# A fused attention and mixture-of-experts kernel: lead of the row maxima from eight to twelve units, first three batches handed over in quarters

## The chip, the cores and the metric

The kernel runs on one core of one Trainium2 chip. The metric is the device time of one execution in microseconds (us), as the median of several runs. TensorE (PE in the profile) does matrix products, VectorE (DVE), ScalarE (ACT) and GpSimd (POOL) work on elements, and SyncE (SP) issues most DMAs. The clock of TensorE is granted by the chip at one of two levels, 1.2 or 2.4 GHz (0.50 and 1.00 in the profile).

## What is computed

Sixteen batches of 512 tokens with 128 features go through a layer norm and an attention with 16 heads of width 8, then through a layer norm and a mixture of eight experts, of which each token takes the best two. Everything is fp32.

```python
result = layernorm(x) @ w_qkv                       # (16, 512, 384): q, k, v, 16 heads of 8
scores = einsum('bnqd,bnkd->bnqk', q, k) / sqrt(128)
ctx = einsum('bnqk,bnkd->bnqd', softmax(scores), v)
x = x + ctx                                         # heads side by side
x = x + moe(layernorm(x))                           # top 2 of 8 experts, silu(gate) * up, down
```

The softmax subtracts the maximum over the keys from each row of scores. That maximum is what this change is about.

## The kernel before

**Two passes over the scores.** For each batch the kernel computes the scores twice. The first pass has queries on the partitions: an operation "max" takes a pair of heads and a tile of 128 queries, so there are `OPS` = 32 operations in a batch. Each is two matmuls into one of two buffers of `pair_ps` (`score_for_max`, L1096 to L1110) and one reduction over 512 keys on VectorE that gives `neg_max` (`take_max`, L723 to L731). The second pass has keys on the partitions (`score`, L1112 to L1121), as the product with v wants it. There ScalarE's exponential (L1044) can't subtract a maximum that differs from column to column, so the maximum goes in as two more rows of the contraction: q's rows have 48 rows of split bf16 parts of q (`STACK`) and 2 rows (`SHIFTS`) with the upper and lower part of the negative maximum. Those face rows of ones in k.

**The hand-over of the maxima.** In before it is done for each half of a batch (16 operations, 4 pairs of heads). It has five steps: GpSimd splits `neg_max` into two bf16 parts (L653 to L663), TensorE transposes them into a slot of the ring (`fill_side`, kind `maxT`, L1079 to L1085), ScalarE copies them to `maxT` (L966 to L970), and SyncE writes them to a scratch in device memory, waits for that, and loads them as rows of q (`load_shift`, L471 to L480). The first score of the half waits for these loads (L1116).

**Units.** Work goes in units: 16 in a batch (`UNITS`), each with four score matmuls (s0 to s3), four exponentials, and a weighing (w: the product of the unit before with v, eight matmul instructions into `pv_ps`). Every engine runs its own instructions in order, and the orders are all drawn from one table, `ORDER` (L51 to L68), one line for a unit, which `jobs()` (L86 to L111) plays batch after batch, from two batches ahead of the first. The words: m0 and m1 are max operations; take and turn bring a finished group of heads out; stats, x, q, k, v are the preparation of a later batch (its statistics, transpose and projections), maxT0 and maxT1 the transposes of the two halves, and a word with "out" in front the copy on ScalarE. A minus behind a word says that it belongs to the unit before.

**The lead.** `LEAD` is 12: the max operations in unit g are those of the scores of unit g + 12, two a unit. So ahead of unit 0 there are 24 operations. The first half of batch 0 is transposed at unit -3, split by GpSimd at unit -4, and loaded by SyncE at unit -2 (`T_SPLIT`, L118, `T_SHIFT`, L122).

**Buffers and waits.** `ring_ps` has three slots for scores and side jobs (`wait_slot`, L359), `pair_ps` two for maxima and turned contexts (`wait_pair`, L383). A matmul of an operation waits until the one two before it is reduced.

**GpSimd and SyncE.** In a unit GpSimd does the statistics, then the split of maxima, then q's split (four operations of a whole batch's q, L565 to L579), then k's. SyncE does load_x, `load_shift`, the writes of q's and k's parts (`put`, L441), the loads of the row tiles (`load_rows`, L453, eight of 192 KB a batch), the load of `x_all`, and weights. q of batch 1 is split at unit -9, k of batch 1 at unit -4, their writes at -7 and -2, its rows loaded at -2 and 0. Of batch 0 the first two pairs of heads are loaded by themselves.

From unit 230 on the expert phase starts beside the last batches (`expert_slot`); its order hangs on the unit numbers.

Of the kernel before, what the change touches and what calls it, by code (L numbers as in the profile page):

```python
# [12 lines left out]
def attention_moe_kernel(  # L13
# [36 lines left out]
    LEAD = 12  # L50
# [27 lines left out]

    SLOTS, FIRST, LATE, EARLY = E * B, -56, 0, 2
# [6 lines left out]
    def jobs():  # L86

        for period in range(-2, B + 1):
            for line, u, name in JOBS:
# [5 lines left out]
                if name[0] == "s" and name[1:].isdigit() and 0 <= g < UNITS * B:  # L95
                    yield "score", g // UNITS, GH * (g % UNITS) + int(name[1:])
                elif name[0] == "m" and name[1:].isdigit() and 0 <= g + LEAD < UNITS * B:
                    yield "max", (g + LEAD) // UNITS, 2 * ((g + LEAD) % UNITS) + int(name[1:])
                elif name == "w" and 0 <= g - 1 < UNITS * B:
                    yield "weigh", (g - 1) // UNITS, (g - 1) % UNITS  # L100
                elif name[:4] in ("take", "turn"):
                    grp = int(name[4:])
                    b = (g - NT * (grp + 1)) // UNITS
                    if 0 <= b < B:
                        yield name[:4], b, grp
                elif name in BATCH_OF or name[:3] == "out":
# [11 lines left out]
    T_SPLIT = tuple(unit_of(f"maxT{half}") - 1 for half in range(2))  # L118
# [3 lines left out]
    T_SHIFT = tuple(unit_of(f"maxT{half}") + 1 for half in range(2))  # L122
# [27 lines left out]
    max_scratch = nc.dram_tensor("max_scratch", (2, 2, SHIFTS, 2, HALF * S), BF16, kind="Internal").ap()  # L150
    route_scratch = nc.dram_tensor("route_scratch", (2, 2, E, NT, 128), FP32, kind="Internal").ap()

    with ExitStack() as whole:
# [29 lines left out]
        with ExitStack() as one:  # L183
# [38 lines left out]
            max_split = sb("max_split", [128, 2, SHIFTS, 2 * HALF * NT], BF16, one)  # L222
# [136 lines left out]
            def wait_slot(pe, job):  # L359
# [13 lines left out]
                elif kind == "v":  # L373
                    pe.wait_ge(v_done, b + 1)
                else:
                    pe.wait_ge(maxT_done, 2 * b + k + 1)
# [58 lines left out]
            def _(sp):  # L435
# [35 lines left out]
                def load_shift(b, half):  # L471

                    sp.wait_ge(maxT_done, 2 * b + half + 1)
                    sp.dma_start(max_scratch[b % 2, half].rearrange("j r (x c) -> (j r x) c", c=128),
                                 maxT[:, half]).then_inc(max_written, 16)
                    sp.wait_ge(max_written, 16 * (2 * b + half + 1))
                    sp.wait_ge(max_rows_in, 32 * (2 * b + half))
                    for r in range(2):
                        sp.dma_start(q_rows[b % 2][64 * r + STACK:64 * r + ROWS, half * HALF:(half + 1) * HALF, :],
                                     max_scratch[b % 2, half, :, r]).then_inc(max_rows_in, 16)  # L480
# [39 lines left out]
                for g in range(BEGIN, END):  # L520
# [3 lines left out]
                    for half in range(2):  # L524
                        b = batch_at(g, T_SHIFT[half])
                        if b is not None:
                            load_shift(b, half)
# [34 lines left out]
            def _(pool):  # L562
# [65 lines left out]
                for g in range(BEGIN, END):  # L628
# [24 lines left out]
                    for half in range(2):  # L653
                        b = batch_at(g, T_SPLIT[half])
                        if b is not None:
                            pool.wait_ge(pair_taken, pair_at["max", b, OPS // 2 * (half + 1) - 1] + 1)
                            if b > 0:
                                pool.wait_ge(maxT_ready, 2 * b + half - 1)
                            nc.gpsimd.tensor_copy(max_split[:, half, 0], neg_max[:, half].rearrange("q r p t -> q (r p t)")  # L659
                                                  ).then_inc(max_hi_done, 1)  # L660
                            pool.wait_ge(max_hi_done, 2 * b + half + 1)
                            nc.gpsimd.tensor_tensor(max_split[:, half, 1], neg_max[:, half].rearrange("q r p t -> q (r p t)"),
                                                    max_split[:, half, 0], ALU.subtract).then_inc(max_split_done, 1)  # L663
# [28 lines left out]
            def _(dve):  # L692
# [30 lines left out]
                def take_max(b, n):  # L723
# [4 lines left out]
                    if k == 0 and b > 0:  # L728
                        dve.wait_ge(max_split_done, 2 * (b - 1) + half + 1)
# [183 lines left out]
            def _(act):  # L913
# [8 lines left out]
                def take_side(kind, b, k):  # L922
# [43 lines left out]
                    if kind == "maxT":  # L966
                        act.wait_ge(maxT_ready, 2 * b + k + 1)
                        if b > 0:
                            act.wait_ge(max_written, 16 * (2 * b + k - 1))
                        nc.scalar.copy(maxT[:, k], where[0:64, 0:64].bitcast(BF16)).then_inc(maxT_done, 1)  # L970
# [85 lines left out]
            def _(pe):  # L1056
                def fill_side(kind, b, k):
# [21 lines left out]
                    if kind == "maxT":  # L1079
                        pe.wait_ge(max_split_done, 2 * b + k + 1)  # L1080
# [3 lines left out]
                        nc.tensor.transpose(where[0:64, 0:64].bitcast(BF16), max_split[:, k].rearrange("q j n -> q (j n)"),  # L1084
# [27 lines left out]
                def score(b, u, j):  # L1112
# [3 lines left out]
                    if u % (UNITS // 2) == 0 and j == 0:  # L1116
                        pe.wait_ge(max_rows_in, 32 * (2 * b + u // (UNITS // 2) + 1))
# [145 lines left out]
```

## Time and profile before

| | us |
|---|---|
| runs (three) | 1063.42, 1063.41, 1057.99; median 1063.41 |
| profiled execution, its time | 1063.82 |
| profiled execution, its span | 1062.0 |
| TensorE busy in the span | 1012.0 |
| VectorE busy | 919.9 |
| ScalarE busy | 804.1 |
| GpSimd busy | 414.6 |

The span begins and ends with the program's instructions, and 1.8 us of the time lie around it. "Busy" is time in which an instruction ran, also where it overlaps with the next. Weight loads of TensorE (PEld) run beside its matmuls. A reduction of maxima takes 1220 ns, but the next starts before it is quite over, so that rows of several give the spacing.

### The profile page before, as it was taken

How to read it: one execution, taken by the hardware profiler on the slowest of the kernel's cores; microseconds unless marked ns; L12 is line 12 of the kernel's file. 1: busy time of each engine (PE TensorE's matmuls, PEld its weight loads, DVE VectorE, ACT ScalarE, POOL GpSimd, SP SyncE). 2: the span in 40 equal slices, each digit the busy share in tenths (PEclk: the TensorE clock that was granted, in tenths of full speed). 3: DMA queues.
4: the chain of work that ended last, by engine and by line, in shares of the span. 5: the costliest groups of instructions: out<-in, count | busy, mean ns of one | idle time of the engine just before them, and what ended most of it. 6: DMA issues, size and time to landing. Idle time of an engine off the chain costs nothing.

```text
span 1062.0 us, 18732 instructions
## 1 busy us (share of the span) xinstructions
PE 1012.0 (95%) x6056; PEld 446.0 (42%) x6056; DVE 919.9 (87%) x1436; ACT 804.1 (76%) x1553; POOL 414.6 (39%) x511
## 2 busy tenths in 40 slices
PE   3699999999999999999999999989899999999998
PEld 1123222222222222223222222223487788788786
DVE  3989999999999999999999998995588889877875
ACT  2078888888888888888888888777567766766654
POOL 5232232653223323323233331002266656655564
PEclk8589999999999999999999999999799999999999
DMA  5353562542534516335255252300431441343250
GB/s 134 79 100 78 126 127 62 108 86 62 111 81 92 111 40 129 84 65 113 61 111 93 51 106 74 55 13 2 160 137 45 179 170 45 146 170 115 77 179 20
DMA packets 72337, 100.84 MB, mean 95 GB/s; under 512 B 9712, under 2 KB 61680, under 8 KB 70192
## 3 DMA queue, kind: packets, MB, share of 16 engines
q1 hardware_dynamic: 71536, 98.93, 37.0%
q8 instruction: 48, 0.79, 0.3%
q10 hardware_dynamic: 704, 0.72, 0.2%
q14 instruction: 49, 0.40, 0.1%
HBM read 69.47 MB, written 30.15 MB: 94 GB/s over the span
## 4 chain that ended last, share of the span: by engine, by line
PE 77%; DVE 17%; issue 3%; ACT 1%; DMA 1%; SPq 0%; POOL 0%; ACTq 0%; DVEq 0%; POOLq 0%
PE pv_ps L1132 20%; PE ring_ps L1120 14%; DVE neg_max L730 13%; PE pair_ps L1107 9%; PE ring_ps L1139 4%; PE ring_ps L1141 4%; PE ring_ps L1140 4%; PE pair_ps L1092 3%; PE pv_ps L1212 3%; PE pv_ps L1214 3%; PE pv_ps L1213 3%; PE ring_ps L1069 2%; PE ring_ps L1072 2%; PE ring_ps L1076 2%; PE pair_ps L1139 1%
## 5 line engine op out<-in xcount | busy, mean ns | idle before, releaser
L730 DVE TENSOR_REDUCE neg_max<-pair_ps 128x2 f32<-128x1024 f32 x512 | 598.9, 1220 | 35.4 <-PE pair_ps L1107 32.7
L1044 ACT ACTIVATE probs<-ring_ps 128x512 f32<-128x512 f32 x1024 | 538.1, 603 | 92.5 <-PE ring_ps L1120 80.0
L1120 PE MATMUL ring_ps<-rows_all 50*128 50x512 bf16 x1024 | 281.0, 387 | 3.7 <-ACT probs L1044 1.5
L1132 PE MATMUL pv_ps<-probs,v_all 128*32 128x512 f32 x2048 | 277.4, 614 | 0.8 <-ACT ctxT L920 0.2
L1107 PE MATMUL pair_ps<-rows_all 48*128 48x512 bf16 x1024 | 231.2, 394 | 26.6 <-DVE neg_max L730 14.6
L1120 PEld LDWEIGHTS ring_ps<-rows_all 50*128 50x128 bf16 x1024 | 72.5, 94 | 271.1 <-ACT probs L1044 206.9
L601 POOL TENSOR_TENSOR gate_wgt<-gate_act,rows_all 128x512 f32<-128x512 f32 x88 | 113.5, 1292 | 107.0 <-ACT gate_act L999 106.9
L1107 PEld LDWEIGHTS pair_ps<-rows_all 48*128 48x128 bf16 x1024 | 52.2, 94 | 130.7 <-DVE neg_max L730 70.2
L659 POOL CAST max_split<-neg_max 128x32 bf16<-128x32 f32 x32 | 6.7, 209 | 254.5 <-DVE neg_max L730 254.5
L999 ACT ACTIVATE gate_act<-ring_ps 128x512 f32<-128x512 f32 x128 | 77.2, 603 | 12.4 <-PE ring_ps L1141 12.1
L1139 PE MATMUL ring_ps<-xnT_hi,w_gu_hi 128*128 128x512 f32 x192 | 80.7, 420 | 0.6 <-DVE hidden_lo L876 0.6
L1141 PE MATMUL ring_ps<-xnT_hi,w_gu_lo 128*128 128x512 f32 x192 | 75.9, 395 | 0.0
L1140 PE MATMUL ring_ps<-xnT_lo,w_gu_hi 128*128 128x512 f32 x192 | 75.8, 395 | 0.0
L1132 PEld LDWEIGHTS pv_ps<-probs,v_all 128*32 128x32 f32 x2048 | 40.9, 108 | 76.8 <-issue 70.4
L993 ACT CAST hidden_hi<-ring_ps 128x512 fp32r<-128x512 f32 x64 | 37.6, 588 | 46.7 <-DVE ring_ps L881 46.7
L993 ACT CAST hidden_hi<-pair_ps 128x512 fp32r<-128x512 f32 x64 | 37.7, 588 | 40.0 <-DVE pair_ps L881 40.0
L601 POOL TENSOR_TENSOR gate_wgt<-gate_act,v_all 128x512 f32<-128x512 f32 x40 | 51.6, 1292 | 35.5 <-ACT gate_act L999 35.5
L876 DVE TENSOR_TENSOR hidden_lo<-pair_ps,hidden_hi 128x512 fp32r<-128x512 f32 x64 | 44.1, 689 | 17.5 <-ACT hidden_hi L993 15.6
L876 DVE TENSOR_TENSOR hidden_lo<-ring_ps,hidden_hi 128x512 fp32r<-128x512 f32 x64 | 44.1, 689 | 13.5 <-ACT hidden_hi L993 11.9
L632 POOL TENSOR_SCALAR ln_var<-ln_mv 128x4 f32<-128x4 f32 x16 | 3.7, 233 | 123.6 <-DVE ln_mv L705 123.6
L1212 PE MATMUL pv_ps<-hidden_hi,w_down_hi 128*128 128x512 f32 x128 | 50.8, 397 | 1.1 <-DVE hidden_lo L876 1.0
L881 DVE TENSOR_TENSOR pair_ps<-pair_ps,gate_wgt 128x512 f32<-128x512 f32 x64 | 44.4, 694 | 7.4 <-PE pair_ps L1141 7.0
(125 smaller groups left out, 1281.6 us busy)
## 6 DMA issues: line engine op xcount, KB each, us to landing
rows_all<-route_scratch SPq DMA_DIRECT2D x11, 1536.0 KB, 10.9
q_scratch<-q_split SPq DMA_DIRECT2D x96, 128.0 KB, 2.4
rows_all<-q_scratch SPq DMA_DIRECT2D x62, 192.0 KB, 5.4
rows_all<-k_scratch SPq DMA_DIRECT2D x62, 192.0 KB, 6.0
k_scratch<-k_split SPq DMA_DIRECT2D x92, 128.0 KB, 2.4
v_all<-route_scratch SPq DMA_DIRECT2D x5, 1536.0 KB, 8.6
rows_all<-route_scratch SPq DMA_DIRECT2D x11, 512.0 KB, 7.5
xin<-n_L_attn_embeddings_dram SPq DMA_DIRECT2D x16, 256.0 KB, 8.0
```

The lines of the kernel that those rows point to most:

```text
L601: nc.gpsimd.tensor_tensor(gate_wgt[:, m % 2], gate_act[:, m % 2], route_all[b % RRING][:, e], ALU.mult).then_inc(gate_wgt_done, 1)
L730: nc.vector.reduce_max(neg_max[:, half, :, pair, t], pair_of(("max", b, n)), AX.X, negate=True).then_inc(pair_taken, 1)
L876: nc.vector.tensor_tensor(hidden_lo[:, m % HRING], up_ps[m % 2], hidden_hi[:, m % HRING].bitcast(FP32), ALU.subtract).then_inc(hidden_lo_d ...
L999: nc.scalar.activation(gate_act[:, m % 2], gate_ps[m % 2], ACT.Silu).then_inc(gate_act_done, 1)
L1044: nc.scalar.activation(probs[:, g % 2, k % GH], slot(("score", b, k)), ACT.Exp, scale=SCALE).then_inc(probs_done, 1)
L1107: last = nc.tensor.matmul(pair_of(("max", b, n))[:, r], q_rows[b % 2][rows, half * HALF + pair, t * 128:(t + 1) * 128], k_rows[b % 2][rows ...
L1120: nc.tensor.matmul(slot(("score", b, GH * u + j)), k_rows[b % 2][rows, pair, t * 128:(t + 1) * 128], q_rows[b % 2][rows, pair, :], start=T ...
L1132: last = nc.tensor.matmul(pv_ps[32 * j:32 * j + 32, :], v_ext[b % 2][:, t, GH * grp + j], probs[:, u % 2, j], start=t == 0, stop=t == NT - 1)
L1139: nc.tensor.matmul(where, w_gu_hi[:, e, columns], x_hi, start=True, stop=False)
L1140: nc.tensor.matmul(where, w_gu_hi[:, e, columns], x_lo, start=False, stop=False)
L1141: return nc.tensor.matmul(where, w_gu_lo[:, e, columns], x_hi, start=False, stop=True)
L1212: nc.tensor.matmul(y_ps, w_down_hi[:, e], hidden_hi[:, m % HRING], start=e == 0, stop=False)
```

## The change

`LEAD` stays 12 as the final value, and a new constant `AHEAD` = 8 says how many units of operations are done ahead of unit 0. A table `ops_at` says which operations stand at each place: two in each of the units -12 to -5, none in units -4 to -1, two in each unit from 0 on, and a third in each of the units 2, 6, 10, 14, 22, 26, 30 and 38 (`MORE_AT`), directly behind the second. From unit 39 on the operations stand where they stood.

The maxima of batches 0, 1 and 2 are handed over in quarters of 8 operations (`QUARTERED`), those of the others in halves as before. For a quarter, the transpose and ScalarE's copy stand behind s1 of the unit that is two after the one with its last operation (`turn_unit`): for batch 0 in units -7, -3, 5 and 8, for batch 1 in 12, 16, 19 and 23, for batch 2 in 27, 30, 34 and 38. GpSimd's split stands two units ahead of it, ahead of q's and k's splits of that unit, and SyncE's write and loads in the unit of the transpose, ahead of its writes of q and k and its row loads. So quarter 0 is split at unit -9, ahead of q's split of batch 1, and quarter 1 at unit -5, ahead of k's. A score in the first three batches waits, at the start of each quarter, for that quarter's loads. The layout of `max_split`, of the scratch and of the loads is changed so that a quarter is contiguous on 32 partitions of `maxT`. The waits count pieces (`piece_at`) in place of halves.

```diff
-    LEAD = 12
+    LEAD, AHEAD = 12, 8
+    QUARTERED = 3
+    MORE_AT = (2, 6, 10, 14, 22, 26, 30, 38)
...
+    ops_at, n = {}, 0
+    for g in range(-LEAD, UNITS * B):
+        for i in range(2):
+            count = (1 if g < AHEAD - LEAD or g >= 0 else 0) + (1 if i == 1 and g in MORE_AT else 0)
+            ops_at[g, i] = range(n, min(n + count, OPS * B))
+            n = ops_at[g, i].stop
+    unit_of_op = {n: g for (g, i), ns in ops_at.items() for n in ns}
+
+    def pieces(b):
+
+        return 4 if b < QUARTERED else 2
+
+    piece_at = {piece: n for n, piece in enumerate((b, k) for b in range(B) for k in range(pieces(b)))}
+    turn_unit = {(b, k): unit_of_op[OPS * b + OPS // 4 * (k + 1) - 1] + 2 for b in range(QUARTERED) for k in range(4)}
...
-                elif name[0] == "m" and name[1:].isdigit() and 0 <= g + LEAD < UNITS * B:
-                    yield "max", (g + LEAD) // UNITS, 2 * ((g + LEAD) % UNITS) + int(name[1:])
+                if name == "s1":
+                    for (b, k), when in turn_unit.items():
+                        if when == g:
+                            yield "outmaxT", b, k
+                            yield "maxT", b, k
+                if name[0] == "m" and name[1:].isdigit():
+                    for n in ops_at.get((g, int(name[1:])), ()):
+                        yield "max", n // OPS, n % OPS
...
-    T_SPLIT = tuple(unit_of(f"maxT{half}") - 1 for half in range(2))
+    split_unit = {(b, k): turn_unit[b, k] - 2 if b < QUARTERED else UNITS * b + unit_of(f"maxT{k}") - 1 for b, k in piece_at}
+    shift_unit = {(b, k): turn_unit[b, k] if b < QUARTERED else UNITS * b + unit_of(f"maxT{k}") + 1 for b, k in piece_at}
...
+                def load_shift(b, k):
+
+                    n = piece_at[b, k]
+                    half, quarters = half_and_quarters(b, k)
+                    pairs = slice(half * HALF + quarters.start * HALF // 2, half * HALF + quarters.stop * HALF // 2)
+                    sp.wait_ge(maxT_done, n + 1)
+                    sp.dma_start(max_scratch[b % 2, half, quarters].rearrange("h j r (x c) -> (h j r x) c", c=128),
+                                 maxT[32 * quarters.start:32 * quarters.stop, half]).then_inc(max_written, 16)
+                    sp.wait_ge(max_written, 16 * (n + 1))
+                    sp.wait_ge(max_rows_in, 32 * n)
                     for r in range(2):
...
+                    for b, k in piece_at:
+                        if split_unit[b, k] == g:
+                            n = piece_at[b, k]
+                            half, quarters = half_and_quarters(b, k)
+                            pool.wait_ge(pair_taken, pair_at["max", b, OPS // pieces(b) * (k + 1) - 1] + 1)
...
-                    if u % (UNITS // 2) == 0 and j == 0:
-                        pe.wait_ge(max_rows_in, 32 * (2 * b + u // (UNITS // 2) + 1))
+                    span = UNITS // pieces(b)
+                    if u % span == 0 and j == 0:
+                        pe.wait_ge(max_rows_in, 32 * (piece_at[b, u // span] + 1))
```

## Rows read from the trace of the kernel before

**Rows 1.** The page, part 1: busy us, share of the span, instructions.

```profile
PE 1012.0 (95%) x6056; PEld 446.0 (42%) x6056; DVE 919.9 (87%) x1436; ACT 804.1 (76%) x1553; POOL 414.6 (39%) x511
```

**Rows 2.** The page, part 5: busy us, mean ns, idle time before and its releaser.

```profile
L730 DVE TENSOR_REDUCE neg_max<-pair_ps 128x2 f32<-128x1024 f32 x512 | 598.9, 1220 | 35.4 <-PE pair_ps L1107 32.7
```

**Rows 3.** Busy time by stretch: us, busy (count) by engine, clock, DMA share, GB/s.

```profile
52.48:61.05 8.57, 8.57 (x35) 3.13 (x36) 6.78 (x13) 4.13 (x8) 3.34 (x5) 0.50 0.81 159
61.00:61.50 0.50, 0.50 (x5) 0.00 (x0) 0.00 (x0) 0.44 (x1) 0.50 (x2) 0.92 1.11 156
```

**Rows 4.** Timeline, 33 to 53 us: start, us, instruction, idle before and releaser.

```profile
33.08 11.41 DVE L730 TENSOR_REDUCE neg_max<-pair_ps 128x2 f32<-128x1024 f32 x10 [0.99 <-PE pair_ps L1107]
33.18 0.61 POOL L573 CAST q_split<-qk_full 128x512 bf16<-128x512 f32 x1 [10.78 <-ACT qk_full L939]
...
37.75 0.61 PE L1107 MATMUL pair_ps<-rows_all 48*128 48x512 bf16 x2 [0.52 <-DVE neg_max L730]
...
42.81 2.07 PE L1072 MATMUL ring_ps<-xnT,w_qk 128*128 128x512 f32 x2
44.55 0.21 POOL L659 CAST max_split<-neg_max 128x32 bf16<-128x32 f32 x1 [7.61 <-DVE neg_max L730]
...
44.84 0.24 POOL L662 TENSOR_TENSOR max_split<-neg_max,max_split 128x32 bf16<-128x32 f32 x1
...
45.78 0.32 PE L1084 MATMUL ring_ps<-ident_bf,max_split 128*64 128x128 bf16 x1
...
46.42 0.48 SPq L474 DMA_DIRECT2D max_scratch<-maxT  x1
...
48.15 0.56 SPq L479 DMA_DIRECT2D rows_all<-max_scratch  x2
...
48.76 3.75 SPq L450 DMA_DIRECT2D k_scratch<-k_split  x6
...
52.48 0.13 PEld L1120 LDWEIGHTS ring_ps<-rows_all 50*128 50x128 bf16 x2
```

**Rows 5.** SyncE's timeline, issues with time to landing (44 to 72), one stretch.

```profile
54.36 0.32 SPq L469 DMA_DIRECT2D rows_all<-q_scratch  x1
...
59.69 0.51 SPq L439 DMA_DIRECT2D xin<-n_L_attn_embeddings_dram  x1
rows_all<-q_scratch SPq DMA_DIRECT2D x4, 192.0 KB, 5.9
...
xin<-n_L_attn_embeddings_dram SPq DMA_DIRECT2D x1, 256.0 KB, 7.9
66.00:68.00 2.00, 1.96 (x16) 0.40 (x15) 1.82 (x2) 2.00 (x4) 0.00 (x0) 1.00 0.40 111
```

**Rows 6.** Busy time by stretch: PE, PEld, DVE, ACT, POOL, then the clock.

```profile
66.18:109.15 42.97, 42.66 (x292) 12.33 (x290) 40.50 (x48) 37.72 (x75) 12.34 (x18) 1.00 0.32 73
109.15:152.12 42.97, 42.66 (x292) 12.33 (x290) 40.51 (x48) 37.72 (x75) 13.56 (x19) 1.00 0.53 119
152.12:163.40 11.28, 11.20 (x74) 2.85 (x72) 11.04 (x10) 10.05 (x20) 2.99 (x5) 1.00 0.52 100
44.49:57.81 13.32, 10.05 (x37) 3.51 (x38) 11.44 (x18) 3.40 (x7) 4.21 (x7) 0.50 0.43 101
57.81:66.18 8.37, 8.10 (x48) 1.47 (x45) 6.03 (x5) 5.92 (x12) 4.16 (x5) 0.80 1.06 171
```

**Rows 7.** The chain that ended last, 20 to 112 us: start, us, what.

```profile
58.62 1.86 PE pv_ps L1132 x8
...
72.80 0.99 PE pv_ps L1132 x8
...
75.93 0.22 PE pair_ps L1107 x2
...
77.14 0.32 PE ring_ps L1120 x2
```

**Rows 8.** Line 474, the write of the maxima: its time to landing.

```profile
DMA to landing us min/median/max: 1.7/1.7/3.6
```

More of the change, by code:

```diff
@@ L105, in jobs @@
                         yield name[:4], b, grp
+                elif "maxT" in name and period + BATCH_OF[name[-5:]] < QUARTERED:
+                    continue
                 elif name in BATCH_OF or name[:3] == "out":
@@ L121, in attention_moe_kernel @@
     T_ROWS = (T_PUT_K, -UNITS)
-    T_SHIFT = tuple(unit_of(f"maxT{half}") + 1 for half in range(2))
     T_LOAD_X1, T_X1 = 1, UNITS + 4
@@ L221, in attention_moe_kernel @@
             neg_max = sb("neg_max", [128, 2, 2, HALF, NT], FP32, one)
-            max_split = sb("max_split", [128, 2, SHIFTS, 2 * HALF * NT], BF16, one)
+            max_split = sb("max_split", [128, 2, 2, SHIFTS, HALF * NT], BF16, one)
             maxT = sb("maxT", [SHIFTS * 2 * HALF * NT, 2, 128], BF16, one)
@@ L523, in _ @@
                         load_x(b)
[L524 to L527, printed above, removed]
+                    for b, k in piece_at:
+                        if shift_unit[b, k] == g:
+                            load_shift(b, k)
                     b = batch_at(g, T_PUT_Q)
@@ L652, in _ @@
                                 nc.gpsimd.memset(earlier[:, :, e, 0:e], 1.0)
[L653 to L656, printed above, removed]
-                            if b > 0:
[L658 to L663, printed above, removed]
+                    for b, k in piece_at:
+                        if split_unit[b, k] == g:
+                            n = piece_at[b, k]
+                            half, quarters = half_and_quarters(b, k)
+                            pool.wait_ge(pair_taken, pair_at["max", b, OPS // pieces(b) * (k + 1) - 1] + 1)
+                            if b > 0:
+                                pool.wait_ge(maxT_ready, earlier_piece(b, k) + 1)
+                            whole = neg_max[:, half].rearrange("q r (h p) t -> q h r (p t)", p=2)[:, quarters]
+                            parts = [max_split[:, half, quarters, j].rearrange("q h (r n) -> q h r n", r=2) for j in range(2)]
+                            nc.gpsimd.tensor_copy(parts[0], whole).then_inc(max_hi_done, 1)
+                            pool.wait_ge(max_hi_done, n + 1)
+                            nc.gpsimd.tensor_tensor(parts[1], whole, parts[0], ALU.subtract).then_inc(max_split_done, 1)
                     b = batch_at(g, T_Q)
@@ L966, in take_side @@
                     if kind == "maxT":
-                        act.wait_ge(maxT_ready, 2 * b + k + 1)
+                        half, quarters = half_and_quarters(b, k)
+                        rows = slice(32 * quarters.start, 32 * quarters.stop)
+                        act.wait_ge(maxT_ready, piece_at[b, k] + 1)
                         if b > 0:
-                            act.wait_ge(max_written, 16 * (2 * b + k - 1))
-                        nc.scalar.copy(maxT[:, k], where[0:64, 0:64].bitcast(BF16)).then_inc(maxT_done, 1)
+                            act.wait_ge(max_written, 16 * (earlier_piece(b, k) + 1))
+                        nc.scalar.copy(maxT[rows, half], where[rows, 0:64].bitcast(BF16)).then_inc(maxT_done, 1)
                 act.wait_ge(weights_in, 32)
@@ L1079, in fill_side @@
                     if kind == "maxT":
-                        pe.wait_ge(max_split_done, 2 * b + k + 1)
+                        half, quarters = half_and_quarters(b, k)
+                        rows = slice(32 * quarters.start, 32 * quarters.stop)
+                        pe.wait_ge(max_split_done, piece_at[b, k] + 1)
                         if b == 0:
@@ L1083, in fill_side @@
                         wait_slot(pe, (kind, b, k))
-                        nc.tensor.transpose(where[0:64, 0:64].bitcast(BF16), max_split[:, k].rearrange("q j n -> q (j n)"),
+                        nc.tensor.transpose(where[rows, 0:64].bitcast(BF16),
+                                            max_split[:, half, quarters].rearrange("q h j n -> q (h j n)"),
                                             ident_bf[:]).then_inc(maxT_ready, 1)
```

24 lines of the change are left out of this document (13 added, 11 removed).

## The prediction

> **What bounds the kernel now.** I read the page first. TensorE is busy 95% of the span, VectorE 87%, ScalarE 76% [rows 1]. So TensorE looks like the bound, and the change seems to remove no work: the same 512 reductions of maxima at 1220 ns [rows 2], with two matmuls each, are still there. That is an average. The change acts only in the first 165 us, so the windows of that stretch are read next, then the timeline around the first hand-over, then the chain.
>
> There are two regimes. **Before the first score** the kernel makes 24 operations "max" (two matmuls and one reduction each), and VectorE alone sets the pace: the row of ten reductions takes 11.41 us, so one comes each 1.13 us, while TensorE needs 0.61 us for its pair even at the low clock [rows 4]. ScalarE stands still until the first exponential. The first score matmul's weight load starts at 52.48 us [rows 4]. The granted clock of TensorE is 0.50 of full (1.2 GHz) in all of this, and it is 0.50 up to 61.0, where it rises to 1.00 [rows 3]; scores ran densely from 52.5 on, with TensorE busy 8.57 of 8.57 us [rows 3].
>
> **From unit 4 on** a batch takes 42.97 us, and in it TensorE is busy 42.66, VectorE 40.50, ScalarE 37.72 us; the next batch is the same to 0.01 us [rows 6]. So three engines are almost in balance, TensorE with 0.3 us of air, VectorE with 2.5, ScalarE with 5. The chain of that stretch runs through TensorE mostly (a max pair adds 0.22 us to it [rows 7]).
>
> **Part 1: the first score moves.** Now 24 operations stand ahead of the first score, and the first half's hand-over (operations 0 to 15) is hidden beside operations 16 to 23. After the change 16 operations stand ahead, and then nothing of that kind for four units. What then is last? Operation 15 is reduced at 33.08 + 11.41 = 44.49 us in both kernels, since neither the row loads of batch 0 nor the operations before it change. k's projection of batch 1 stands between, at 42.81 for 2.07 us, so TensorE is free at 44.88 [rows 4]. Then comes the transpose of quarter 1. It needs GpSimd's split, which follows operation 15 at once: the rows 44.55 (0.21) and 44.84 (0.24) end at 45.08 [rows 4]. In the trace of before, 0.70 us lie from there to the transpose at 45.78, but two max pairs stood ahead of it there; without them I take 0.2 us, so a transpose at 45.3 for 0.32 us, and scores from 45.6. The first score needs only quarter 0. Its last reduction ends at 44.49 - 8 x 1.13 = 35.4. The hand-over of before took 45.78 - 44.55 = 1.23 us to the transpose, 0.64 from there to the write, 1.73 from the write to the two loads [rows 4], and a load of this kind I take at the write's 1.7 us to landing [rows 8]: 35.5 + 1.2 + 0.6 + 1.7 + 0.6 + 1.7 = 41.3, four us before its reader. **Gain: 52.5 - 45.6 = 6.9 us.** The ends: if the transpose needs the old 0.70 us behind the split, 6.4; if it doesn't hold up the scores behind it at all, 7.3.
>
> What is moved past what: on GpSimd the split of quarter 0 now waits for operation 7 (35.4) ahead of q's split, which began at 33.18 [rows 4], so that starts some 2.8 us later. Behind it stand SyncE's q writes, which also stand behind quarter 0's write and the wait for it; all are through by about 45, and the row loads of batch 1 need k as well, whose writes end at 48.76 + 3.75 = 52.5 [rows 4]. So the row loads stay at 54.36 [rows 5]: nothing lost. Quarter 0's transpose on TensorE falls in a stretch where it idles beside reductions (1.13 - 0.61 = 0.5 us each): 0 to 0.3 us, taken as 0.
>
 The extra operation of unit 2 falls here, where VectorE idles: in 57.81 to 66.18 it is busy 6.03 of 8.37 us [rows 6], so 1.13 us fits into 2.3, and TensorE pays for it 0.22 (high clock) to 0.6 us (low). I take 0.2.
>
> **Part 3: seven more operations in a full loop.** The other seven extras stand in units 6 to 38. On VectorE that is 7 x 1.13 = 7.9 us. What can swallow them is its idle time from unit 4 on: 42.97 - 40.50, 42.97 - 40.51 and, for the last units, 11.28 - 11.04, in sum 5.2 us [rows 6]. So the loop grows by 2.7 us if every gap is used and by 7.9 if none is. On TensorE alone they would cost 7 x 0.22 = 1.5 us [rows 7], less than VectorE's lower end, so VectorE is the one that counts. With both at over 94% I don't expect all gaps to be used: there are only two buffers of maxima, an extra operation stands directly behind another in TensorE's order, and a TensorE that waits for VectorE there starts its scores late. But VectorE behind its plan has always an operation ready, which closes its gaps. I take two thirds of the slack as used: 7.9 - 3.4 = **4.5 us**.
>
> **Part 4: five more hand-overs.** From unit 0 to 44 there are ten quarters instead of five halves. Each brings a transpose (0.32 us at the low clock [rows 4], so I take 0.2 at the high), a copy on ScalarE, which has 5 us of air per batch [rows 6], two short operations on GpSimd (busy 12 to 14 us of 43 [rows 6]) and three DMAs. On TensorE 5 x 0.2 = 1.0 us at most, 0 where VectorE leads; taken 0.5 us. The bounds are 0 and 1.2.
>
> What is at risk is one hand-over by its time. Quarter 2 of batch 0 is written behind unit 5's second score. In before that score stands at about 70.0 and unit 8 starts at 77.14 [rows 7]; after, at about 63.5 and 71. SyncE issued the row loads of batch 1 until 59.2 and xin's at 59.69; that one took 7.9 us to land, so until 67.6, and the DMA engines' share falls to 0.40 in 66 to 68 [rows 5]. A write of this kind took 1.7 us in the median and 3.6 at worst, the worst behind loads of weights [rows 8]. So 63.9 + 3.6 = 67.5, loads at 67.6 to 68.2, landed by 70: a margin of 1 us. Taken 0 to 1 us, 0.
>
> The Trainium skill, page "DMA: Bandwidth & Descriptors", section "Queues, rings and completion order", says that each DMA engine takes the descriptors of one ring in order, which speaks against this hand-over: a small write waits for all the rows ahead of it. By it this write would land with xin's load, at 67.6 or a little later, so here the margin shrinks by 0.1 us and the sum stays; what it makes of the later hand-overs is rival C.
>
> **Sum.** -6.9 + 0.2 + 4.5 + 0.5 = **-1.7 us**. From unit 38 on both kernels have the same lead and the same order, so nothing more comes or goes. The profiled execution took 1063.82 us with a span of 1062.0; less 1.7 gives 1062.1. It lies 0.4 us over the median of the three runs shown (1063.41; one of them is at 1057.99), so on that base 1061.7. I say 1062. About 0.5% (5.3 us) is what a measurement of this kernel can tell from no change.
>
> A cross-check: VectorE's whole work is the same in both, so what is gained up to unit 38 is idle time of VectorE that vanishes. Of that there is 1.88 + 2.34 + 5.17 = 9.4 us between 44.49 and 163.40 [rows 6]. But the new order itself opens some: 2.5 us from 44.49 to the first new reduction at 47.0, and about 1.3 in unit 1 behind v's projection (2.0 us at the low clock). And 1.2 stay open in the cold units. So the gain can't be over 9.4 - 5.0 = 4.4 us.
>
> **Rivals.**
> A, *the gaps are all used*: VectorE never idles from unit 4 to 38. The gain is then the 4.4 us of the cross-check: 1059.4. For it: a delayed VectorE finds both buffers full. Against: TensorE has only 0.3 us per batch to catch up.
> B, *the clock doesn't follow*. Its rise stays near 61, and 6.9 us more of the loop run at the low clock. A weighing takes 1.86 us in cold and 0.99 in warm [rows 7], so up to half of that, 3.4 us, is lost: 1065.5. For it: TensorE ran a pair of 0.61 us in each 1.13 us ahead of the scores [rows 4], and the clock stayed low. Against: the work of units 0 to 3 is the same, only earlier. The page "TensorE: Matmul & The Clock Gate" of the Trainium skill (Part 1, the HAM clock gate) says that the gate's timing runs freely and doesn't reset when a kernel starts; by that the rise need not follow the scores by exactly 6.9 us.
> C, *the hand-overs come late* (slower). The mechanism: SyncE issues in order and waits for each max write; where it meets a batch's eight row loads of 192 KB (units 5, 16 and 30 to 32), the write and then the loads land behind them. If each takes the 5.9 us of a row load [rows 5] instead of 1.7, a hand-over takes some 12 us, and four units (10.7 us) of lead don't cover it and its preparation: 3 us in each of three places, in sum +9 - 1.7: 1071. It decides from a landing later than the start of the unit that reads it, at 71 us for the first. Against it: only one of the three has its loads right in front, as unit 16's stand ahead by 3 us.
> D, *no slack used, all of it paid* : +7.9 + 1.2 + 0.6 - 6.4 = +3.3: 1067.
> E, *the shift is worth more*: the median of before is drawn up by an accident of the clock, and the new one falls to the 1058 seen once. 1057.5.
>
> **How the numbers follow.** Forecast (1060 to 1064.5) 0.52; A 0.12; B 0.12; D 0.10; C 0.07; E 0.07. The range from 1057.8 to 1067.5 leaves out C and most of E. Faster by over 0.5% (below 1058.1) is E and a tail of A: 0.11. Slower by over 0.5% (over 1068.7) is C and a tail of D: 0.10. Same 0.79.
>
> **What would show it.** First score at 45.5 to 46 us; the clock's rise near 54; the row loads still from 54.4; the first copy of a context to ctxT, in unit 4, at about 61; the batch from unit 4 to 20 at about 45 us instead of 42.97, with VectorE busy over 97% of it; the first steady unit (38) 1 to 3 us earlier than now, and from there no change. Wrong would be: a first score at 47 or later (the transpose of quarter 1 holds it), a wait of a score for rows_all's DMA at unit 8, or batches that grow by less than 1 us (then the gain is 5).

## The result: slower by 0.85%, and the profile after

The changed kernel takes 1071.33 us in the median of five runs (1069.32 to 1072.43), the kernel before 1062.22 us in five runs (the three of above and two more). The ratio is 1.0085, with a 95% interval of 1.0059 to 1.0110. The profiled execution took 1072.43 us with a span of 1070.0. The forecast was 1062 with a range up to 1067.5.

The page, part 1 and the line of part 5 that answers to [rows 2]:

```profile
span 1070.0 us, 18806 instructions
PE 1015.4 (95%) x6062; PEld 446.3 (42%) x6062; DVE 919.8 (86%) x1436; ACT 807.1 (75%) x1559; POOL 416.6 (39%) x523
...
L770 DVE TENSOR_REDUCE neg_max<-pair_ps 128x2 f32<-128x1024 f32 x512 | 598.5, 1219 | 45.0 <-PE pair_ps L1152 41.9
```

The work is the same as in [rows 1, 2]; TensorE has six more transposes. No engine's busy time moved by more than 3.4 us. But VectorE now stood idle for 45.0 us ahead of its reductions instead of 35.4: the engines wait more.

First the start. The timeline of the changed kernel around the two first hand-overs, which answers to [rows 4]:

```profile
33.14 11.41 DVE L770 TENSOR_REDUCE neg_max<-pair_ps 128x2 f32<-128x1024 f32 x10 [0.99 <-PE pair_ps L1152]
...
35.57 0.20 POOL L701 CAST max_split<-neg_max 128x16 bf16<-128x16 f32 x1 [13.23 <-DVE neg_max L770]
...
38.07 0.54 SPq L518 DMA_DIRECT2D rows_all<-max_scratch  x2
...
44.89 0.22 POOL L703 TENSOR_TENSOR max_split<-neg_max,max_split 128x16 bf16<-128x16 f32 x1
...
45.16 0.29 PE L1128 MATMUL ring_ps<-ident_bf,max_split 128*32 128x128 bf16 x1 [0.21 <-POOL max_split L703]
45.38 0.35 PEld L1166 LDWEIGHTS ring_ps<-rows_all 50*128 50x128 bf16 x2
...
54.44 0.31 SPq L505 DMA_DIRECT2D rows_all<-q_scratch  x1
```

This part went as worked out. The first score comes at 45.38 us instead of 52.48, the row loads of batch 1 stay where they were (54.44, before 54.36), and the clock is at full level from 53 us on. The next windows show it (columns as in [rows 6]):

```profile
45.30:53.00 7.70, 7.70 (x32) 2.92 (x33) 4.74 (x11) 4.66 (x10) 6.79 (x9) 0.50 0.32 83
...
53.00:54.00 1.00, 0.79 (x9) 0.17 (x5) 0.18 (x1) 0.61 (x2) 1.00 (x2) 1.00 0.67 190
```

Then the loop. Once in four units ScalarE copies a finished group of contexts to `ctxT`. Its start is a clean milestone, since one stands at the same place of the order in both kernels, in units 4, 8, 12 and so on. The windows between these copies, from unit 4 to unit 40, first in the kernel before:

```profile
68.06:80.31 12.25, 12.21 (x82) 3.50 (x81) 11.87 (x13) 10.76 (x22) 4.00 (x6) 1.00 0.14 36
80.31:90.67 10.36, 10.25 (x70) 2.76 (x68) 9.21 (x10) 9.33 (x18) 0.65 (x3) 1.00 0.15 39
90.67:100.44 9.77, 9.65 (x70) 2.58 (x66) 9.37 (x11) 8.29 (x18) 3.29 (x4) 1.00 0.31 80
100.44:111.03 10.59, 10.55 (x76) 3.48 (x75) 10.05 (x18) 9.34 (x19) 4.40 (x6) 1.00 0.84 157
...
143.41:154.00 10.59, 10.55 (x76) 3.48 (x75) 10.05 (x18) 9.34 (x19) 4.39 (x6) 1.00 0.94 165
154.00:166.24 12.24, 12.19 (x82) 3.50 (x81) 11.87 (x13) 10.76 (x21) 5.22 (x7) 1.00 0.47 104
```

and in the changed one:

```profile
61.07:75.16 14.09, 13.24 (x85) 3.65 (x84) 12.97 (x14) 11.03 (x23) 3.89 (x6) 1.00 0.48 80
75.16:86.83 11.67, 11.11 (x73) 2.81 (x71) 10.51 (x11) 9.56 (x20) 1.25 (x4) 1.00 0.26 70
86.83:98.39 11.56, 10.20 (x72) 2.42 (x68) 10.98 (x12) 8.95 (x19) 3.10 (x5) 1.00 0.57 139
98.39:110.00 11.61, 10.98 (x77) 3.66 (x76) 9.64 (x18) 9.45 (x20) 5.99 (x9) 1.00 0.67 133
...
145.85:161.85 16.00, 13.11 (x77) 3.77 (x76) 10.17 (x18) 9.68 (x21) 4.76 (x8) 0.79 0.72 147
161.85:175.53 13.68, 12.84 (x84) 3.57 (x83) 12.87 (x14) 10.95 (x21) 5.18 (x7) 1.00 0.25 68
...
61.07:110.00 48.93, 45.53 (x301) 12.54 (x299) 44.10 (x52) 38.98 (x79) 14.23 (x23) 1.00 0.50 104
```

The copy of unit 4 is 6.99 us early, that of unit 40 9.29 us late (175.53 against 166.24). So the stretch between grew by 16.3 us where 5.0 had been allowed. Over unit 4 to 20 VectorE is busy 44.10 of 48.93 us, 90%, where it was 94% before: the contrary of a VectorE that fills its gaps. Three things are in the rows. Eight of the nine groups of four units grew by 0.9 to 1.8 us. The group from unit 16 to 20 (98.39 to 110.00) grew by 1.02 without one extra operation in it; it has a transpose (unit 19) where before has none. And one group, unit 32 to 36, grew by 5.41 and has a mean clock of 0.79. The timeline in it:

```profile
148.27 1.04 POOL L673 TENSOR_TENSOR ln_rstd<-ln_var,minus_half 128x4 f32<-128x4 f32 x1
...
149.41 3.13 POOL L678 TENSOR_SCALAR xn<-xin,ln_mv,ln_rstd 128x128 f32<-128x128 f32 x4
...
149.80 0.39 PE L1166 MATMUL ring_ps<-rows_all 50*128 50x512 bf16 x1
...
152.49 0.20 POOL L701 CAST max_split<-neg_max 128x16 bf16<-128x16 f32 x1
152.77 0.22 POOL L703 TENSOR_TENSOR max_split<-neg_max,max_split 128x16 bf16<-128x16 f32 x1
...
153.05 0.29 PE L1128 MATMUL ring_ps<-ident_bf,max_split 128*32 128x128 bf16 x1 [2.86 <-POOL max_split L703]
...
155.08 1.93 PE L1178 MATMUL pv_ps<-probs,v_all 128*32 128x512 f32 x8
```

In unit 32 GpSimd has the statistics and the normalisation of batch 4 to do, and only behind them the split of batch 2's quarter 2. TensorE reaches the transpose of unit 34 and stands for 2.86 us. Then its weighing takes 1.93 us instead of 0.99 to 1.06: the clock fell.

### The profile page after: what moved, and what is told of

Its sections match the earlier page's. It is cut to its first block, busy times and chain, and to the rows that moved or that the text cites. A ratio compares the mean times of both kernels' runs of the same rounds, so it can differ in the third digit from the quotient of the medians.

```text
span 1070.0 us, 18806 instructions
## 1 busy us (share of the span) xinstructions
PE 1015.4 (95%) x6062; PEld 446.3 (42%) x6062; DVE 919.8 (86%) x1436; ACT 807.1 (75%) x1559; POOL 416.6 (39%) x523
## 4 chain that ended last, share of the span: by engine, by line
PE 81%; DVE 13%; issue 2%; ACT 2%; DMA 1%; POOL 1%; SPq 0%; ACTq 0%; DVEq 0%; POOLq 0%
PE pv_ps L1178 21%; PE ring_ps L1166 15%; PE pair_ps L1152 10%; DVE neg_max L770 9%; PE ring_ps L1185 4%; PE ring_ps L1187 4%; PE ring_ps L1186 4%; PE pv_ps L1258 3%; PE pair_ps L1137 3%; PE pv_ps L1260 3%; PE pv_ps L1259 3%; PE ring_ps L1111 2%; PE ring_ps L1118 2%; PE ring_ps L1114 1%; PE pair_ps L1185 1%
## 5 line engine op out<-in xcount | busy, mean ns | idle before, releaser
L1152 PE MATMUL pair_ps<-rows_all 48*128 48x512 bf16 x1024 | 228.7, 392 | 26.3 <-DVE neg_max L770 14.4
L701 POOL CAST max_split<-neg_max 128x32 bf16<-128x32 f32 (+1 forms) x38 | 7.8, 205 | 289.9 <-DVE neg_max L770 289.9
L921 DVE TENSOR_TENSOR ring_ps<-ring_ps,gate_wgt 128x512 f32<-128x512 f32 x64 | 44.5, 695 | 7.2 <-PE ring_ps L1187 5.9
```

Source lines behind the costliest of these rows:

```text
L921: nc.vector.tensor_tensor(up_ps[n % 2], up_ps[n % 2], gate_wgt[:, n % 2], ALU.mult).then_inc(hidden_done, 1)
L1152: last = nc.tensor.matmul(pair_of(("max", b, n))[:, r], q_rows[b % 2][rows, half * HALF + pair, t * 128:(t + 1) * 128], k_rows[b % 2][rows ...
```

## The experiments

Growth below is always the time from the context copy of unit 4 to that of unit 40 over the same 98.18 us of before (166.24 - 68.06). These times repeat to 0.02 us where kernels share an order, so one profile is enough for tenths. The whole time varies by several us from execution to execution, with where the clock rises or dips at the start and in the expert phase. The ratios are estimated from all runs, so they need not be the quotient of the two medians.

**e1_quarters_only**: the hand-overs without the shorter lead.

```diff
-    LEAD, AHEAD = 12, 8
-    MORE_AT = (2, 6, 10, 14, 22, 26, 30, 38)
+    LEAD, AHEAD = 12, 12
+    MORE_AT = ()
```

> The first part of the change alone: hand-over in quarters for three batches, with the lead of twelve units from the start (24 operations ahead of unit 0, no extra operations in the loop). It has five hand-overs more than before inside the loop. Theory T (the hand-overs themselves cost): the group of units 16 to 20 of the changed kernel grew by 1.0 us with a third hand-over and no extra operation, so each additional hand-over costs 0.8 to 1.0 us and this kernel is 4 to 5 us slower than before, near 1067. Rival O (the extra operations cost all of it): the hand-overs cost 0.2 us each as in the prediction, so 1063 to 1064.

1067.67 us, ratio 1.0056 (1.0036 to 1.0076). Growth 5.1 us: by group 0.32, 0.73, 0, 1.34, 0.32, 0.73, 0, 1.34, 0.33. The four groups with an additional hand-over (units 9, 17, 25 and 33) carry 4.1 of it. The other 1.0 stands in the groups of units 5, 21 and 37, whose hand-over before had too, behind s3 of the unit ahead. Theory T holds: the hand-overs cost by themselves, about 1 us for each additional one, five times the prediction's price for TensorE (0.2) and ten times what it took (0.5 for five).

**e2_turn_35**: one hand-over a unit later.

```diff
+    turn_unit[2, 2] += 1
```

> The changed kernel, with one hand-over (batch 2, quarter 2) moved by one unit, from unit 34 to 35, and so its split on GpSimd from unit 32, where it stands behind the normalisation of batch 4, to unit 33. Theory Q (the split stood in GpSimd's queue behind 4.4 us of normalisation, TensorE waited 2.9 us for it and lost its clock): the stretch from the context copy of unit 32 to that of unit 36 falls from 16.0 to between 11 and 12 us, the clock stays at 1.00 there, and the whole is 4 to 5 us faster than the changed kernel, 1066 to 1067.5. Rival D (the stretch is long because row loads, weights and the write of the maxima crowd the DMA engines, 7.0 us to landing): 15 to 16 us as before and 1071.

1066.89 us, ratio 1.0042 (1.0027 to 1.0058). The group from unit 32 to 36 takes 11.42 us (144.43 to 155.85) instead of 16.00: grown by 0.83, not 5.41. All other groups are as in the changed kernel to 0.01 us. In GpSimd's timeline the split still stands right behind the normalisation, but TensorE isn't there yet, and the clock stays:

```profile
147.99 3.12 POOL L679 TENSOR_SCALAR xn<-xin,ln_mv,ln_rstd 128x128 f32<-128x128 f32 x4
151.07 0.20 POOL L702 CAST max_split<-neg_max 128x16 bf16<-128x16 f32 x1
```

```profile
152.00:155.00 3.00, 2.96 (x23) 0.67 (x24) 2.25 (x2) 2.10 (x6) 0.00 (x0) 1.00 1.16 199
```

The DMA engines are full here too (1.16), so rival D falls. Growth is 11.7 us in all: that is the changed kernel without the accident, and the base for what follows.

**e13_split_first**: the same by the other way, GpSimd's block of splits in front of its block of statistics, every unit unchanged.

```diff
+                    for b, k in piece_at:
+                        if split_unit[b, k] == g:
+                            ...
                     b = batch_at(g, T_STATS)
                     if b is not None:
                         pool.wait_ge(mv_done, b + 1)
...
-                    for b, k in piece_at:
-                        if split_unit[b, k] == g:
-                            ...
```

> The changed kernel, in which GpSimd's splits stand ahead of the statistics and the normalisation of their unit instead of behind; every unit is the same, the transpose of batch 2's quarter 2 stays at unit 34. Only in unit 32 do the two meet. Theory Q: the growth of 5.4 us between the context copies of unit 32 and 36 falls to 0.8 to 1.5 us, the clock stays at 1.00 there. If the cause were the unit itself or the DMAs, it stays over 4 us.

The group grew by 0.11 us, less than expected; all others are as in the changed kernel. The clock is 1.00 throughout, also in the windows from 149 to 155 us. Its single run took 1066.17 us. Theory Q is shown from two sides: one split in GpSimd's queue, and what it drew after it, is 4.6 us of the 16.3 by e2_turn_35 and 5.3 by this kernel, which leaves every unit where it was. (In e2_turn_35 the hand-over has a price again at its new place.)

**e3_short_reduce, e4_short_matmul, e14_both_short**: what an extra operation costs. In the eight extra ones VectorE reads 64 of 512 keys, or TensorE writes 64 of 512 columns, or both; all on top of e2_turn_35.

```diff
+    extra = {ops_at[g, 1][-1] for g in MORE_AT}
...
+                    columns = slice(0, 64 if OPS * b + n in extra else S)
-                    nc.vector.reduce_max(neg_max[:, half, :, pair, t], pair_of(("max", b, n)), AX.X,
+                    nc.vector.reduce_max(neg_max[:, half, :, pair, t], pair_of(("max", b, n))[:, :, columns], AX.X,
...
```

This is the edit of the reductions; the matmuls get the same `columns` for what they read of k and write.

> As e2_turn_35, but the reductions of the eight extra operations read 64 of 512 keys, so that VectorE's part of an extra operation shrinks from 1.13 to some 0.25 us while TensorE's stays. It leaves out that part of the maxima. If VectorE's time is what an extra operation costs (theory V): eight times 0.7 to 0.9, 5 to 7 us less than e2_turn_35 in the loop. If it is TensorE's matmuls and their place in its order (theory P): under 2 us less.

> As e2_turn_35, but the matmuls of the eight extra operations write 64 of 512 columns, so that TensorE's part of an extra operation shrinks to a few hundredths of a us while VectorE still reduces 512 columns. It leaves out that part of the scores for the maxima. Theory V: 0 to 1 us less than e2_turn_35. Theory P: 1.5 to 3 us less.

> e3_short_reduce and e4_short_matmul in one: of the eight extra operations the matmuls write 64 columns and the reductions read 64. It leaves out that part of the maxima. Growth from unit 4 to 40 was 11.7 us with whole extras, 10.0 with short reductions, 11.5 with short matmuls, 6.8 without extras. Theory B (either engine alone is late enough to carry the cost, so shortening one shows little): 7 to 8.5 us. Theory O (their place in TensorE's order, one directly behind another with two buffers, and the waits that go with it): 9.3 to 10 us, as with short reductions.

Growth 10.0, 11.5 and 9.4 us, against 11.7 with whole operations (single runs of 1064.95, 1067.39 and 1061.40 us). A short reduction took 0.28 us, so some 0.9 us of VectorE's time went from each, and 1.7 us of the loop went for the lot: 0.6 and 0.7 us in the first and the last group (units 6 and 38), nothing in those of units 10 and 14. Theory V (5 to 7 us) fell, and P (1.5 to 3 us from short matmuls) fell too, with 0.2. With both short it is 2.3, on the side of theory O.

**e10_extras_left_out**: the extra operations left out altogether, so their maxima are wrong.

```diff
                     for n in ops_at.get((g, int(name[1:])), ()):
+                        if n in extra:
+                            continue
                         yield "max", n // OPS, n % OPS
...
```

GpSimd's split then waits for the last operation that is left.

> As e2_turn_35, but the eight extra operations are left out altogether (no matmuls, no reduction, no place in the order; their maxima stay zero, or those of the batch before). So the quarters' hand-overs remain and their units are the same. Cumulated growth from the context copy of unit 4 to that of unit 40, which is 11.7 us in e2_turn_35 and 10.0 with short reductions: theory R (a transpose in the middle of a unit takes one of three ring slots, TensorE then waits for ScalarE, about 1 us for each of the additional hand-overs) says that 5 to 7 us of growth remain. Theory O (the extra operations cost it by their place in the orders, each about 1.2 us) says 0 to 3 us remain.

Growth 6.8 us (165.02 - 60.02 = 105.00), by group 1.77, 0.57, 0.72, 1.02, 0.44, 0.48, 0.40, 0.84, 0.58: inside theory R's 5 to 7 us. Its single run took 1058.40 us.

The 1.77 of the first group holds something that e2_turn_35 doesn't have. The timeline in units 7 and 8, some instructions left out:

```profile
68.36 1.06 PE L1184 MATMUL pv_ps<-probs,v_all 128*32 128x512 f32 x8
68.57 0.55 SPq L522 DMA_DIRECT2D rows_all<-max_scratch  x2
69.36 0.39 PE L1172 MATMUL ring_ps<-rows_all 50*128 50x512 bf16 x1
70.40 0.39 PE L1172 MATMUL ring_ps<-rows_all 50*128 50x512 bf16 x1 [0.65 <-DVE neg_max L775]
...
72.91 1.06 PE L1184 MATMUL pv_ps<-probs,v_all 128*32 128x512 f32 x8
```

The matmul at 70.40 is the first score of unit 8, the one that waits for the loads of quarter 2. The row names a reduction, but a score waits only for these loads and for its slot, and the exponential that frees the slot was over by 69.3; the loads were issued from 68.57 to 69.12, behind a write that took 5.7 us to land. With the extra operation of unit 6 gone TensorE is there too early. From one weighing to the next it is 4.55 us here and 3.59 in the changed kernel (70.44 to 74.03), so this wait cost 0.96 us. Without it the hand-overs in quarters cost 6.82 - 0.96 = 5.86 us, and the seven extra operations between unit 4 and 40 cost 11.70 - 5.86 = 5.84 us, 0.8 each: 2.3 of it is their length, the other 3.6 their place, one directly behind another before two buffers (argued from e14, not tried in another place).

**e11_holes**: in the kernel before, four slots of the ring given away to nothing.

```diff
                     yield "score", g // UNITS, GH * (g % UNITS) + int(name[1:])
+                    if name == "s1" and g in (9, 17, 25, 33):
+                        yield "hole", g // UNITS, g
...
-    ring_at = {job: n for n, job in enumerate(job for job in jobs() if job[0] == "score" or job[0] in SIDES)}
+    ring_at = {job: n for n, job in enumerate(job for job in jobs() if job[0] in ("score", "hole") or job[0] in SIDES)}
...
+                if kind == "hole":
+                    kind, b, k = ring[n - RING]
```

> The kernel before, in which four places in the order of the ring (behind s1 of units 9, 17, 25 and 33) are given to jobs that have no instruction at all: the ring's next users move on by one slot. No transpose, no copy, no split, no DMA is added. e1_quarters_only, with real hand-overs at these places, grew by 0.73 and 1.34 us in the two groups of units that hold one. Theory R (the slot is the price): this kernel grows by 0.4 to 1.1 us in the same groups, 2 to 4 us in all. Rival W (the price is the work: 0.23 us on TensorE, 0.26 on ScalarE and the trips between them): 0 to 0.2 us a group, under 0.8 us in all.

Growth 3.85 us: 0.72 and 1.20 in the groups with a hole, twice, and 0 elsewhere. The 1.20 is a little over the 1.1 expected. Real hand-overs there gave 0.73 and 1.34. So at these places nearly the whole price is the slot, and hardly any of it the transpose, the copy, the split or the DMAs. TensorE's timeline (matmuls) in unit 9, in this kernel and then in the kernel before:

```profile
79.25 0.39 PE L1124 MATMUL ring_ps<-rows_all 50*128 50x512 bf16 x2
79.48 0.38 PE L1111 MATMUL pair_ps<-rows_all 48*128 48x512 bf16 x2
80.53 0.39 PE L1124 MATMUL ring_ps<-rows_all 50*128 50x512 bf16 x1 [0.67 <-ACT probs L1048]
80.84 1.07 PE L1136 MATMUL pv_ps<-probs,v_all 128*32 128x512 f32 x8
```

```profile
80.17 0.39 PE L1120 MATMUL ring_ps<-rows_all 50*128 50x512 bf16 x2
80.40 0.38 PE L1107 MATMUL pair_ps<-rows_all 48*128 48x512 bf16 x2
80.62 0.38 PE L1120 MATMUL ring_ps<-rows_all 50*128 50x512 bf16 x1
81.04 1.06 PE L1132 MATMUL pv_ps<-probs,v_all 128*32 128x512 f32 x8
```

In before the third score follows the pair of scores by 0.45 us. With the hole it needs the slot of the score two before it instead of three before it. It follows by 1.28 us, when ScalarE is done with that one, and the weighing queued behind it goes late from 0.87 to 1.59 us behind the pair: the 0.72 us of the group. TensorE starts nothing of what is queued behind the score in the 0.67 us of its wait. At the places of the changed kernel's own hand-overs (units 5, 8, 12 and so on) no hole was tried; that the slot is the price there too is taken over from here.

**e6_behind_s3**: the hand-overs of quarters behind s3 instead of s1, on top of e2_turn_35.

```diff
-                if name == "s1":
+                if name == "s3":
                     for (b, k), when in turn_unit.items():
```

> As e2_turn_35, but the transpose and copy of every quarter stand behind s3 of their unit instead of behind s1, where before had maxT1. Theory R: behind s3 a weighing or the next unit's start covers the round trip of the slot, so 2 to 4 us less than e2_turn_35, 1063 to 1065. Rival (any further side job costs its own time wherever it stands): within 1 us of e2_turn_35, 1066 to 1067.5.

Growth 10.4 us against 11.7 in e2_turn_35, so the place is worth 1.3, less than the 2 to 4 expected. It gains in the groups to unit 16 (1.79 to 0.99) and 36 (0.83 to 0.14) and loses in the one to unit 24 (0.95 to 1.49). The whole shows nothing: 1066.53 us, ratio 1.0047 (1.0029 to 1.0066), which is in the rival's range and not in theory R's 1063 to 1065. A place of this kind must be looked for unit by unit.

**e5_two_quartered, e8_two_behind_s3, e12_one_quartered**: fewer quarters, extras earlier.

```diff
-    QUARTERED = 3
-    MORE_AT = (2, 6, 10, 14, 22, 26, 30, 38)
+    QUARTERED = 2
+    MORE_AT = (2, 4, 6, 10, 14, 18, 22, 26)
```

e8 adds the edit of e6. e12 has `QUARTERED = 1` and `MORE_AT = (1, 2, 3, 4, 6, 8, 9, 11)`.

> The changed kernel with only batches 0 and 1 in quarters and the extra operations in units 2, 4, 6, 10, 14, 18, 22 and 26, so that batch 2 finds its full lead. The splits of batch 2 return to the places of before, none behind a normalisation. Theory Q plus R: the 4.6 us of the wait at unit 34 go, and two hand-overs fewer save 1 to 2 us: 1064.5 to 1066.5. Rival V (VectorE needs the slack, which is now denser used): 1067 to 1069.

> e5_two_quartered with the hand-overs of the quarters behind s3. By theory R another 1.5 to 3 us less than e5_two_quartered: 1062 to 1064, level with before or just under. If it doesn't matter where they stand: as e5_two_quartered.

> Only batch 0 in quarters; the extra operations in units 1, 2, 3, 4, 6, 8, 9 and 11, so that the halves of batch 1 find their lead of twelve units at their old places. Two hand-overs of quarters remain in the loop, one more than before. From the numbers so far: shift of the start -7.0, extra operations 8 times 0.7 = 5.6 (in so dense a row up to 1.0 each, 8), hand-overs 1.5 to 2: between 0 and 3 us slower than before, 1061 to 1064. If VectorE were free in the cold units (the first three extras): 1 us less, level with before or under it.

| kernel | growth us | median us | before beside it | ratio, 95% |
|---|---|---|---|---|
| e5 | 9.1 | 1063.35 | 1060.58 | 1.0027 (1.0013 to 1.0041) |
| e8 | 8.0 | 1063.53 | 1060.58 | 1.0023 (1.0006 to 1.0040) |
| e12 | 6.4 | 1063.50 | 1062.63 | 1.0022 (0.9997 to 1.0047) |

e5 came out 1 us under what theory Q plus R had said, e12 inside its range; of e8's extra 1.5 to 3 us the trace shows 1.1 and the median none. The copy of unit 40 comes 2.0, 1.0 and 0.6 us later than in the kernel before, against 3.3 in e2_turn_35 and 9.3 in the changed kernel. All three ratios lie below that of the changed kernel; among the three the whole times tell nothing, and e12 can't be told from the kernel before. None beats it. In e12 the clock fell back to 0.50 from 60.7 to 64.1 us, across the copy of unit 4 (62.29), so its start gave 5.8 us and not 7, and some of that fall is in its growth.

## Why the prediction was wrong

The sum of the prediction was -6.9 + 0.2 + 4.5 + 0.5. Measured up to unit 40:

| part | predicted | measured | from |
|---|---|---|---|
| 1 and 2, start and cold stretch | -6.7 | -7.0 | copy of unit 4, after |
| 3, seven extra operations in the loop | +4.5 | +5.8 | e2 less e10, without e10's wait of 0.96 |
| 4, hand-overs in quarters | +0.5 (0 to 1.2) | +5.9 | e10 without that wait |
| 4, one late split and the clock it cost | 0 | +4.6 | after less e2 |
| sum | -1.7 | +9.3 | 175.53 - 166.24 |

The span grew by 8.0, since the expert phase gave back some 1.4 us. The -7.0 is that of one execution: with the same or nearly the same start the copy of unit 4 came 7.1 to 8.7 us early in e2, e3, e4, e5, e10, e13 and e14, as the clock rose 5.5 to 8.1 us behind the first score there (7.6 in the changed kernel, 8.6 in before).

**Part 1 and 2 held**: a transpose at 45.16 (45.3 said), a first score at 45.38 (45.6), row loads unmoved, and the clock's rise moving along with the scores, to about 1 us. The loads of quarter 0 were there sooner than worked out (issued at 38.07, where 41.3 was said for their landing), which changed nothing. Rival B fell.

**Part 3 was 1.3 us short, and its reason held only in part.** VectorE was said to lead and to use two thirds of its slack, busy over 97% in a batch of about 45 us. The batch from unit 4 to 20 took 48.93 us with VectorE at 90%, idle more than before, and taking 0.9 us from each extra reduction gave back 0.2 us each. That 4.5 came so near to 5.8 is partly luck. The cross-check fell with it: VectorE's idle time ahead of its reductions did not vanish, it grew by 9.6 us.

**Part 4 is the step that failed**: "Each brings a transpose ..., a copy on ScalarE ..., two short operations on GpSimd ... and three DMAs. On TensorE 5 x 0.2 = 1.0 us at most". That priced a hand-over by the work of its instructions. It didn't price the slot of `ring_ps` that the transpose takes. Three slots are what lets TensorE run ahead of ScalarE over a weighing of 1.0 us; with one gone, a score waits, and the weighing behind it with it. e11 shows 0.72 and 1.20 us for a slot with nothing in it, at the places of e1's hand-overs; the changed kernel's ten, five more than before, cost 5.9 us. The upper bound of 1.2 us was no bound, as it came from busy time alone.

The trace of before had a hint, in what was waited for in its batch from unit 4 to 20 (in total, times, longest):

```profile
PEld ring_ps L1120 <- ACT probs L1044: 12.5, 19, 0.8
```

The weight loads of the score matmuls wait for ScalarE's exponentials in 19 places. The air of 5 us in [rows 6] is what ScalarE's busy time leaves, and says nothing about how soon it gives a slot back.

**Part 4's second failure** is a queue that wasn't walked. Part 1 followed what quarter 0's split passes on GpSimd, and that was not done for the ten in the loop. Unit 32 is where the statistics of batch 4 come, and the split was put into the same unit behind them: 0.23 + 1.04 + 3.13 us of work, which every batch brings, where the splits of the kernel before all stand in other units.

**The rivals.** C had the time (1071) by luck, with the wrong mechanism. The hand-over did meet other loads: the write of unit 5's quarter took 4.4 us to land, the longest in the kernel 7.0 us. But in the changed kernel's loop no score waits for the loads behind it. Those of unit 8 are the closest:

```profile
68.36 0.55 SPq L518 DMA_DIRECT2D rows_all<-max_scratch  x2
...
71.44 0.39 PE L1166 MATMUL ring_ps<-rows_all 50*128 50x512 bf16 x2
```

The second of the two matmuls is unit 8's first score. The margin was small, as the prediction said: in e10, where TensorE is there earlier, it is gone, at 1.0 us and not at rival C's 3. D (1067) is close to what e2_turn_35 gives, for another reason. The Trainium skill ("DMA: Bandwidth & Descriptors", "Queues, rings and completion order") says that a DMA engine takes the descriptors of one ring in order. These landing times agree with it, 4.4 and 7.0 us against 1.7 in the median, and in the changed kernel nothing hung on them.

## What to carry to other kernels

A side job that passes through a ring of buffers can cost the slot before it costs its own time. Where an engine runs ahead by two or three buffers, ask what the in-order engine does next if it has one fewer: leave a hole in the ring and measure. When something is left out to price it, look whether what comes earlier now waits for something new. When a step is moved or multiplied, write down for every copy of it what stands ahead of it in each engine's queue in that very unit, and not for the first one alone.

## What the runs showed of the hardware

A single gap of some 3 us in TensorE's work, in a loop that is otherwise full, cost another 1.7 to 2.4 us. From 149.80, the last score, to 153.26, just behind the transpose, TensorE was busy 0.60 us; the clock was then at 0.50 (1.2 GHz) for the next windows, though the work in them was dense:

```profile
152.00:155.00 3.00, 1.95 (x8) 0.53 (x8) 1.08 (x1) 0.92 (x3) 0.91 (x3) 0.50 1.09 216
155.00:158.00 3.00, 3.00 (x17) 0.42 (x20) 1.27 (x2) 1.28 (x3) 0.00 (x0) 0.50 1.10 211
158.00:161.00 3.00, 2.96 (x20) 0.67 (x24) 2.26 (x2) 1.97 (x5) 0.00 (x0) 0.87 0.17 38
```

Of the 4.6 us that e2_turn_35 took away and the 5.3 that e13_split_first did, 2.9 are the wait; the other 1.7 and 2.4 came with it, and the clock's fall is what the rows show there. TensorE's other gaps in the changed kernel's loop, of up to 0.9 us, left the clock at 1.00. A gap that long isn't needed, though. In e12_one_quartered the clock fell behind a stretch in which TensorE stood for 0.41 and 0.74 us:

```profile
57.00:60.70 3.70, 2.55 (x19) 0.66 (x19) 3.70 (x5) 1.72 (x5) 0.41 (x2) 1.00 1.05 165
60.70:64.20 3.50, 3.50 (x17) 0.86 (x9) 2.20 (x2) 1.82 (x5) 0.00 (x0) 0.51 1.00 146
```
